# Experts' weights spread as rows through DRAM and multiplied in by GpSimd, in a transformer block on one core

**Profile.** How to read it: one execution, slowest core, us unless ns; L and a number is a source line. 1 busy time by engine, 2 the same in 40 slices (tenths; PEclk the granted TensorE clock), 3 DMA queues, 4 the chain that set the end, 5 groups by cost and what they waited for, 6 DMA issues and landing times.

```text
span 429.2 us, 15598 instructions
## 1 busy us (share of the span) xinstructions
PE 368.8 (86%) x7005; PEld 254.3 (59%) x7005; DVE 262.4 (61%) x840; ACT 174.5 (41%) x358; POOL 7.3 (2%) x13
## 2 busy tenths in 40 slices
PE   0799995987899757699999999998999998885992
PEld 0366695754587656596546677775666456553552
DVE  3625656572254797653298996539887626877643
ACT  1352262133045624366754234673334673126211
POOL 1000001000001000001000000001000000000000
PEclk9999997999899959799899999999999988999998
DMA  8986007001005100000025000000000000000000
GB/s 240 258 163 112 3 4 125 3 5 29 3 5 99 28 3 5 4 3 2 2 57 92 2 3 5 28 3 2 2 2 6 7 19 0 0 2 24 0 2 24
DMA packets 22105, 14.75 MB, mean 34 GB/s; under 512 B 6748, under 2 KB 20168, under 8 KB 21912
## 3 DMA queue, kind: packets, MB, share of 16 engines
q1 hardware_dynamic: 20968, 12.52, 13.4%
q10 hardware_dynamic: 1072, 1.25, 0.9%
HBM read 11.62 MB, written 2.15 MB: 32 GB/s over the span
## 4 chain that ended last, share of the span: by engine, by line
PE 59%; DVE 26%; ACT 8%; issue 5%; DMA 1%; ACTq 0%; DVEq 0%
PE PS L1424 44%; PE PS L1436 12%; DVE SM L1043 4%; PE PS L1442 2%; DVE rs L851 2%; DVE rs L849 2%; DVE rs L850 2%; DVE x_all L878 2%; DVE ffn L1128 2%; DVE ffn L1114 1%; DVE stat L1014 1%; DVE SM L1046 1%; DMA x_all<-L_attn_hidden_states 1%; DVE st L856 1%; ACT L576 1%
## 5 line engine op out<-in xcount | busy, mean ns | idle before, releaser
L1424 PE MATMUL PS<-x2T,w 128*128 128x512 f32 x128 | 68.4, 638 | 4.9 <-DVE ffn L1114 2.3
L1424 PE MATMUL PS<-xnT,wtap 128*128 128x512 f32 x96 | 48.5, 647 | 1.2 <-ACT xnT L454 1.2
L601 ACT ACTIVATE ffn<-PS 128x512 f32<-128x512 f32 x36 | 21.3, 592 | 55.1 <-PE PS L1424 47.0
L1424 PEld LDWEIGHTS PS<-w,ffn 128*128 128x128 f32 x256 | 32.4, 197 | 9.4 <-issue 4.8
L1436 PE MATMUL PS<-XV,sq 32*32 32x64 f32 (+1 forms) x1920 | 32.3, 224 | 6.7 <-issue 6.2
L1424 PE MATMUL PS<-toep,v 128*128 128x128 f32 (+2 forms) x288 | 37.5, 279 | 0.1
L1424 PE MATMUL PS<-w,ffn 128*128 128x128 f32 x256 | 35.3, 287 | 2.5 <-DVE ffn L1128 2.5
L1424 PEld LDWEIGHTS PS<-toep,v 128*128 128x128 f32 (+1 forms) x288 | 35.0, 191 | 3.6 <-issue 1.9
L1436 PEld LDWEIGHTS PS<-XV,sq 32*32 32x32 f32 x1920 | 28.7, 118 | 10.2 <-issue 8.6
L1424 PEld LDWEIGHTS PS<-x2T,w 128*128 128x128 f32 x128 | 21.2, 196 | 21.7 <-issue 11.4
L1128 DVE TENSOR_TENSOR ffn<-ffn,PS 128x512 f32<-128x512 f32 x36 | 24.5, 683 | 13.6 <-PE PS L1424 10.8
(11 more groups left out here) (191 smaller groups left out, 624.9 us busy)
## 6 DMA issues: line engine op xcount, KB each, us to landing
v<-v_phases SPq DMA_DIRECT2D x16, 288.0 KB, 5.6
x_all<-L_attn_hidden_states ACTq DMA_DIRECT2D x8, 128.0 KB, 7.6
toep<-fir_matrix SPq DMA_DIRECT2D x1, 1024.0 KB, 9.3
w<-L_ffn_W SPq DMA_DIRECT2D x4, 256.0 KB
v_phases<-vP SPq DMA_DIRECT2D x4, 256.0 KB, 3.2
out<-x_all SPq DMA_DIRECT2D x8, 128.0 KB, 2.0
toep<-fir_matrix SPq DMA_DIRECT2D x1, 512.0 KB, 10.0
w<-L_ffn_W SPq DMA_DIRECT2D x1, 512.0 KB
```

The costliest lines, as they stand in the source:

```text
L601: eng.activation(sg[:, n % 2, :], gate_bank(k, j), ACT.Silu).then_inc(s["sg_ready"], 1)
L1424: return T.matmul(o, lhsT, rhs, start=start, stop=stop)
```

**Timings so far.**

- time, median of 3 runs: 438.12 us (432.44 to 453.87)
- the profiled execution, its own time: 430.76 us
- its span in the trace: 429.2 us
- PE busy: 368.8 us, 86%
- PE weight loads busy: 254.3 us, 59%
- DVE busy: 262.4 us, 61%
- ACT busy: 174.5 us, 41%
- POOL busy: 7.3 us, 2%
- chain that ended last, by engine: PE 59%, DVE 26%, ACT 8%, issue 5%, DMA 1%
- granted PE clock, mean: 0.944

**Computes.**

```python
scores = softmax(xf @ Wg.T)                      # 16 experts
wk, idx = top_k(scores, 2)
cw = sum(one_hot(idx, 16) * wk[..., None], 1)    # token x expert, two entries per token
u, g = split(einsum('td,edh->teh', xf, W1))      # 64 hidden units an expert
h = u * silu(g)
z = einsum('te,teh,ehd->td', cw, h, W2)
ys = gated_mlp_act(xf @ Ws1) @ Ws2               # a shared expert, 128 hidden units
x = x + LN(z + ys)
```

**Patch.** The weights are transposed in float32 (16 rows) instead of as three bf16 parts, copied to SBUF, written to DRAM, and read back so that each hidden unit's partition holds its expert's row: two transfers of 256 KB for two pairs, eight transfers a tile, into buffers for four pairs' rows. POOL multiplies them into silu(gate), in place; DVE's product of the two and PE's 32 products with `selb` are gone. silu(gate) has four buffers instead of two. In tile 3 the gate and the up projection rotate over three banks each. The last chunk's state update of the scan is left out. All engines' lists of calls are arranged anew, in all tiles, and `keep_warm` (PE products of no use to the result) is called for 134 products instead of 56.

```diff
-        sg, sc, hT = ffn[:, 0:2, :], ffn[:, 2:4, :], ffn[:, 4:6, :]
+        sg, hT = ffn[:, 0:4, :], ffn[:, 4:6, :]
...
-        cw3 = sb("cw3", [128, A, 8, E], bf16)
-        cwT = sb("cwT", [48, TT], bf16)
+        cwT = sb("cwT", [E, TT])
+        wrow = sb("wrow", [128, 4, TT])
...
         def gate_bank(k, j):
-            return bank(0 if k == TILES - 1 and j % 2 else 4)
+            return bank((4, 0, 2)[j % 3] if k == TILES - 1 else 4)
 
         def up_bank(k, j):
-            return bank(1 if k == TILES - 1 and j % 2 else 5)
-
-        def weight_bank(k, j):
-            return bank(2 + j % 2) if k == TILES - 1 else bank(4)
+            return bank((5, 1, 3)[j % 3] if k == TILES - 1 else 5)
...
+            def weigh_expert(k, j):  # GpSimd
+                n = (PAIRS + 1) * k + j
+                eng.wait_ge(s["wrow1_in" if (j - 1) % 4 > 1 else "wrow0_in"], 32 * (2 * k + (j - 1) // 4 + 1))
+                eng.wait_ge(s["sg_ready"], n + 1)
+                eng.tensor_tensor(out=sg[:, n % 4, :], in0=sg[:, n % 4, :], in1=wrow[:, (j - 1) % 4, :], op=ALU.mult).then_inc(s["sc_ready"], 1)
...
+            def spill_shares(k):  # SyncE
+                eng.wait_ge(s["cwT_ready"], k + 1)
+                eng.dma_start(cw_dram[k], cwT[:, :]).then_inc(s["cw_spilt"], 16)
+
+            def spread_shares(k, i):
+                if i == 0:
+                    eng.wait_ge(s["cw_spilt"], 16 * (k + 1))
+                pair = PAIRS * k + 2 * i
+                if pair > 2:
+                    eng.wait_ge(s["sc_ready"], pair - 2)
+                for e in range(2):
+                    eng.dma_start(wrow[64 * e:64 * e + 64, 2 * (i % 2):2 * (i % 2) + 2, :],
+                                  cw_dram[k].rearrange("(t e) n -> e t n", e=2)[e, 2 * i:2 * i + 2, :].partition_broadcast(64)).then_inc(s["wrow1_in" if i % 2 else "wrow0_in"], 16)
...
             regroup(2)
+            spill_shares(0)
+            spread_shares(0, 0)
+            spread_shares(0, 1)
+            spread_shares(0, 2)
+            spread_shares(0, 3)
             regroup(3)
...
             def expert(k, j):  # ScalarE
-                if n >= 2:
-                    eng.wait_ge(s["h_ready"], n - 1)
-                eng.activation(sg[:, n % 2, :], gate_bank(k, j), ACT.Silu).then_inc(s["sg_ready"], 1)
+                if n >= 4:
+                    eng.wait_ge(s["h_ready"], n - 3)
+                eng.activation(sg[:, n % 4, :], gate_bank(k, j), ACT.Silu).then_inc(s["sg_ready"], 1)
...
-                link(V.tensor_tensor(cw[:, :, :], cw[:, :, :], rsum[:, :].unsqueeze(2).to_broadcast([128, A, E]), ALU.mult))
-
-                link(V.tensor_copy(cw3[:, :, 0, :], cw[:, :, :]))
-                link(V.tensor_tensor(cwr[:, 0, :, :], cw[:, :, :], cw3[:, :, 0, :], ALU.subtract))
-                link(V.tensor_copy(cw3[:, :, 1, :], cwr[:, 0, :, :]))
-                link(V.tensor_tensor(cwr[:, 1, :, :], cwr[:, 0, :, :], cw3[:, :, 1, :], ALU.subtract))
-                V.tensor_copy(cw3[:, :, 2, :], cwr[:, 1, :, :]).then_inc(s["cw_ready"], 1)
+                V.tensor_tensor(cw[:, :, :], cw[:, :, :], rsum[:, :].unsqueeze(2).to_broadcast([128, A, E]), ALU.mult).then_inc(s["cw_ready"], 1)
...
-            def weigh_expert(k, j):  # VectorE
-
-                n = (PAIRS + 1) * k + j
-                eng.wait_ge(s["sg_ready"], n + 1)
-                eng.wait_ge(s["wts_ps"], PAIRS * k + j)
-                V.tensor_tensor(sc[:, n % 2, :], sg[:, n % 2, :], weight_bank(k, j), ALU.mult).then_inc(s["sc_ready"], 1)
...
-                V.tensor_tensor(hT[:, n % 2, :], a_[:, n % 2, :], up_bank(k, j), ALU.mult).then_inc(s["h_ready"], 1)
+                V.tensor_tensor(hT[:, n % 2, :], sg[:, n % 4, :], up_bank(k, j), ALU.mult).then_inc(s["h_ready"], 1)
...
             def scan_update(k, n):  # TensorE
+                if NCH * k + n + 1 < NCH * TILES:
+                    for b, g in pairs(n):
+                        t = mm4(bank(0)[:, 128 + 32 * b:160 + 32 * b], kB[k % 2][:, g, :], u[:, b, :])
+                    t.then_inc(s["ds_ps"], 1)
...
             def router_weights(k):
                 eng.wait_ge(s["cw_ready"], k + 1)
-                for a in range(A):
-                    t = T.transpose(bank(6)[:, 0:256].bitcast(bf16)[:, 128 * a:128 * a + 128],
-                                    cw3[:, a, :, :].rearrange("p c e -> p (c e)"), identb[:, :])
-                t.then_inc(s["cwT_ps"], 1)
+                transposes(6, lambda a: cw[:, a, :], cols=E).then_inc(s["cwT_ps"], 1)
...
             def expert_gate(k, j):
-                elif j > 1:
-                    eng.wait_ge(s["sc_ready"], PAIRS * k + j - 1)
-                elif j > 0:
-
+                elif n > 0:
                     eng.wait_ge(s["sg_ready"], n)
...
-            def expert_weights(k, j):
-                if j == 1:
-                    eng.wait_ge(s["cwT_ready"], k + 1)
...
-                mm(weight_bank(k, j), selb[:, j - 1, :], cwT[:, :]).then_inc(s["wts_ps"], 1)
...
             x2_transposes(3)
...
             router(3)
...
+            expert_gate(3, 0)
+            expert_gate(3, 1)
+            expert_up(2, 8)
             router_weights(3)
...
```

More of the change, by code:

```diff
@@ L305, in build @@
             re_out       ... exponentials
-            cw_ready     the experts' weights, in three parts
+            cw_ready     the experts' weights
             cwT_ps       ... transposed, in PSUM
             cwT_ready    ... in SBUF
+            cw_spilt     ... in DRAM
+            wrow0_in     two pairs' weights, a row for each hidden unit
+            wrow1_in     ... the two after these
             gate_ps      an expert's gate
-            wts_ps       a pair's weights, a row for each hidden unit
             up_ps        an expert's up projection
@@ L371, in fir1_stream @@
                                   .to_broadcast([128, A, H, DH]), op=ALU.mult).then_inc(s["mix_in"], 1)
-            for k in range(TILES):
-                fir1_stream(k)
+            def weigh_expert(k, j):
[3 more added lines that the diff above has]
+                eng.tensor_tensor(out=sg[:, n % 4, :], in0=sg[:, n % 4, :], in1=wrow[:, (j - 1) % 4, :], op=ALU.mult).then_inc(s["sc_ready"], 1)
+            fir1_stream(0)
+            fir1_stream(1)
+            fir1_stream(2)
+            weigh_expert(0, 1)
+            weigh_expert(0, 2)
+            weigh_expert(0, 3)
+            weigh_expert(0, 4)
+            weigh_expert(0, 5)
+            weigh_expert(0, 6)
+            weigh_expert(0, 7)
+            fir1_stream(3)
+            weigh_expert(0, 8)
+            weigh_expert(1, 1)
+            weigh_expert(1, 2)
+            weigh_expert(1, 3)
+            weigh_expert(1, 4)
+            weigh_expert(1, 5)
+            weigh_expert(1, 6)
+            weigh_expert(1, 7)
+            weigh_expert(1, 8)
+            weigh_expert(2, 1)
+            weigh_expert(2, 2)
+            weigh_expert(2, 3)
+            weigh_expert(2, 4)
+            weigh_expert(2, 5)
+            weigh_expert(2, 6)
+            weigh_expert(2, 7)
+            weigh_expert(2, 8)
+            weigh_expert(3, 1)
+            weigh_expert(3, 2)
+            weigh_expert(3, 3)
+            weigh_expert(3, 4)
+            weigh_expert(3, 5)
+            weigh_expert(3, 6)
+            weigh_expert(3, 7)
+            weigh_expert(3, 8)
         @block.sync
@@ L415, in _ @@
             regroup(2)
+            spill_shares(0)
[3 more added lines that the diff above has]
+            spread_shares(0, 3)
             regroup(3)
+            spill_shares(1)
+            spread_shares(1, 0)
+            spread_shares(1, 1)
             store(0)
-            store(1)
+            spread_shares(1, 2)
+            spread_shares(1, 3)
+            spill_shares(2)
+            spread_shares(2, 0)
+            spread_shares(2, 1)
+            store(1)
+            spread_shares(2, 2)
+            spread_shares(2, 3)
+            spill_shares(3)
+            spread_shares(3, 0)
+            spread_shares(3, 1)
             store(2)
+            spread_shares(3, 2)
+            spread_shares(3, 3)
             store(3)
@@ L717, in _ @@
             values_by_phase(3)
+            expert(0, 5)
+            scan_u(2, 3)
+            mix_square(1)
+            expert(0, 6)
+            scan_u(2, 4)
             silu_and_square(3, 0)
-            mix_square(1)
+            scan_u(2, 5)
             betas(3)
             silu_and_square(3, 1)
-            scan_u(2, 3)
+            scan_u(2, 6)
             o_features(1)
             y_squares(1)
+            scan_u(2, 7)
             norms_back(3)
-            scan_u(2, 4)
-            expert(0, 4)
-            expert(0, 5)
+            expert(0, 7)
+            scan_out(2)
+            delta_stream(2)
+            fir_out(3, 0)
             x1_norm(1)
+            fir_out(3, 1)
             x2_features(1)
[L731 to L734, removed]
+            fir_out(3, 2)
             tables_of(ACT.Exp)
             router_exp(1)
```

(221 more changed lines are left out.)

756 lines of the change are left out of this document (278 added, 478 removed).

**Effect.** The edit cost 1.1% of the run time.

| | before | after |
|---|---|---|
| ratio of comparable runs, after to before | | 1.0112 (95%: 1.0059 to 1.0164) |
| profiled execution, span | 429.2 us | 437.3 us |
| PE busy / not busy in the span | 368.8 / 60.4 us | 384.8 / 52.5 us |
| DVE, POOL busy | 262.4, 7.3 us | 250.5, 51.4 us |
| mean granted PE clock | 0.944 | 0.945 |

The kernel became 1.1% slower.

The account below looks back on a forecast made before the run. PE was taken to bound the kernel through the expert stages, busy 86% of the span. The terms -9.4 - 3 + 3, some 9 us off the profiled 430.76, gave 422 us, range 408 to 438.

Parts of the forecast that it names:

- 24 x 0.393 = 9.4 us off the path: Tiles 0 to 2: 24 of PE's weight products, at 0.393 us each, leave the path, saving 9.4 us.
- the 12 forecast for PE and DVE: Tiles 0 to 2: 9.4 us of PE weight products plus some 3 us of waits on DVE come off.
- Some 3 us of waits on DVE: Tiles 0 to 2: with DVE's multiplications gone, some 3 us of waits on DVE come off the path.
- The last tile: Tile 3: transposed weights to last down projection takes 24.4 us instead of 21.3, about 3 us more.
- The trip itself: Last tile: weights go out (2.6 us at most) and back (about 5.4); first pair weighed some 8.4 us after the transposes.
- The way to slower that was named: 78 added warming products (22 us) fall half on the path, row transfers delay tile 3's FIR transfers: 442 us; slower, chance 0.2.
- The new order and the removed state update are not priced: Whole kernel: the rearranged calls and the dropped state update were given no size in the sum.

**Why the prediction was wrong.**

It said 422 us, faster by 9 us from the profiled execution's 430.76; comparable runs came out 1.1% slower, and the two profiles have spans of 437.3 and 429.2 us. Its range, 408 to 438, did not hold the median of 439.65 us.

**The main cause of the outcome** is the new arrangement of the calls ahead of the weights' first use. That it costs time by itself is shown by a run: the kernel before, with its weights still made by PE and multiplied in by DVE, given only the new order up to the end of the second tile's scan, was 2.8% slower (1.8 to 3.8%). In the profile of the changed kernel that scan ends at 189.0 us instead of 183.0, at the same mean granted clock (0.92), which is 6.0 of the 8.1 us between the profiles. The order takes tile 1's levels (steps of its delta rule, done ahead of its scan) out of tile 0's scan, so that the second scan starts 39.0 us behind the first instead of 22.7, and it puts 40 warming products (PE products of no use to the result) into the second scan. These can't simply go: without them the granted clock from 160 to 200 us fell from 1.00 to 0.59 and the kernel was 2.35% slower than before instead of 1.1%. How the 6.0 us divide between the moved work and the place of the low clock stays open: between the scans the clock was 0.81, and in the kernel before 1.00.

**"24 x 0.393 = 9.4 us off the path", for PE's weight products in the first three tiles, was the step that failed.** It took PE's busy share (86%) for a limit, so that a microsecond of product removed would be a microsecond gained. In the part behind that scan, which has the expert steps, the changed kernel took 248.3 us where the kernel before took 246.2, at a clock of 0.96 in both and with PE busy about equally long (225.6 and 223.9 us): the products of weights were gone, and warming products had taken their place. Without anything in their place they gave little too. With the new weighing alone, in the order of calls and with the 56 warming products of before, the kernel was 2.3% slower (0.5 to 4.1%), at a lower granted clock; compared at one clock by a line fitted to all runs it was still 3.3 us slower, with 6.6 us lost in the last tile, so that the tiles before gave at most some 3 us and not the 12 forecast for PE and DVE. And with the changed kernel's 67 warming products of this part taken out PE was busy 11.1 us less and idle 11.7 us more, and the part took 248.9 us, at a clock of 0.94. A PE time that came free there became waiting, or was taken back by a lower clock. With the old order up to the end of the second scan and the new weighing behind it, the rest took 246.8 us, level with before at the same clock of 0.96. So the new weighing, in lists made for it, gained nothing.

**The clock was left out.** TensorE's clock has two levels here, 1.2 and 2.4 GHz, and a granted clock of 1 is the higher one throughout. Where the 40 products of the second scan were taken out, PE was busy 27.3 of 40 us instead of 33.9 and the clock fell to 0.59; the lower clock took back what a shorter chain would have given. Over all runs of eight variants one line fits, 0.39 us of span for each us at the lower level. Without 107 warming products the changed kernel would by that line be 14 us shorter at one clock (8.5 by the runs of the ratios alone), yet its clock fell from about 0.945 to 0.88 and it was not shown to be faster than before (ratio 1.022, 0.989 to 1.055). The Trainium skill's page "TensorE: Matmul & The Clock Gate", section "HAM oscillation — how this bites in real kernels", describes a kernel whose waits let TensorE fall back to the low clock again and again; the 0.59 and 1.00 above agree with it.

**"Some 3 us of waits on DVE" off** was not found: PE's time not busy in the expert part stayed as it was, 22.7 us against 22.3, although DVE was busy 8 us less in it.

**The last tile: the size came out, the reason did not.** 24.4 us were forecast from the transposed weights to the last down projection, and 24.3 measured (21.3 before). The trip itself was near the forecast, 7.7 us from the transposes to GpSimd's first product (8.4 forecast). But PE worked without a wait through all of it, on products that the new lists had kept back, and from the copy of the last tile's transposed activations to the end of the program it took 38.5 us, against 38.3: the 3 us were not lost, and that the number fits is luck. Where the lists were left as they were, the trip was a bare wait: PE idle for 7.56 us and 27.9 us to the last down projection.

**The way to slower that was named** had the added warming products fall half on the path, for 442 us, with the row transfers holding up the last FIR transfers. The first half of it was not far off: PE was busy 16.0 us longer and idle only 7.9 us less. Its 78 products are 75, and the 0.287 us that it took for a product is the mean of one record: a product takes two, each of some 0.14 us busy (35.3 us for 256), so its 22 us came out near the measured 23.1 by luck. The second half was not seen: nothing on PE waited for a FIR transfer.

**"The new order and the removed state update are not priced"** is the sentence in which the outcome lay: that order made the part ahead of the weights' use 6.0 us longer in the profiles, a part that the sum did not look at, while the expert steps, which were to gain, came out 2.1 us longer.

**What to carry to other kernels.**

Work taken off a busy engine is worth what the waits behind it allow, not its duration; delete other work of that engine first (here products of no use to the result) and see whether time, idle time or a lower clock comes out. Read variants at one granted clock before reasoning on a difference of one or two per cent: a plain line of span against time at the lower level is a first estimate, and the clock stretch by stretch shows where the low level lies, which an equal mean hides (0.92 in both kernels here, with 1.00 against 0.81 between the scans). And when a diff rearranges every engine's list, price that as a change of its own, first of all in the parts where nothing else has changed.

**What the runs showed of the hardware.**

GpSimd and DVE held each other up where DVE added or multiplied two operands from SBUF. A product of GpSimd took 1.27 us as a rule; three in a row took 8.61 us while DVE mixed the streams, and one of them 4.20. DVE's sum of 128x1536, 1.74 us in the mean of the kernel before, took 2.71 beside them, and a sum of 128x512 took 1.75 instead of 0.68. The timeline after:

```profile
223.37 3.88 DVE L1111 TENSOR_TENSOR SM<-SM,wt 128x3584 f32<-128x3584 f32 x1
...
224.18 8.61 POOL L371 TENSOR_TENSOR ffn<-ffn,wrow 128x512 f32<-128x512 f32 x3 [17.37 <-ACT ffn L671]
...
227.29 2.71 DVE L1114 TENSOR_TENSOR SM<-SM 128x1536 f32<-128x1536 f32 x1
...
231.59 1.75 DVE L1117 TENSOR_TENSOR SM<-SM 128x512 f32<-128x512 f32 x1
```

The Trainium skill's page "SBUF — State Buffer", section "SBUF: two separate sides", says that a DVE instruction with two inputs in SBUF and a GpSimd instruction that reads SBUF block each other for a whole instruction, whichever starts first; these rows agree. POOL's products took 4.9 us more than at 1.267 us each (45.4 less 32 x 1.267), nearly all of it in this one place, and DVE waited for POOL's products for 3.9 us in all.

One and the same order of calls is not granted one clock. The 397 records of PE between the first two scans took 22.70 us at 1.00 in the kernel before, 27.45 at 0.77 and 38.94 at 0.52 in two runs with its order in this part, with PE busy for 96% of the stretch or more in all three.
